# AV matmuls behind the scores of the next half step in a fused attention and FFN block

### What is the reference?

```python
# x: (8, 2048, 1024)
# B, T, C = 8, 2048, 1024; H = 16 heads of dh = 64; nc = 8 chunks of cs = 256 tokens
qkv = x @ Wqkv.T
q, k, v = heads(qkv)                       # split, then by head, then by chunk
lam = sigmoid(relu(log(pos + 1) @ Wl1.T + bl1) @ Wl2.T + bl2).T
scores = einsum('bhnqd,bhnkd->bhnqk', qc, kc) * dh ** -0.5 * lam[None, :, :, None, :]
out = einsum('bhnqk,bhnkd->bhnqd', softmax(scores), vc)
x = layernorm(x + out @ Wout.T + bout)
# FFN, one expert of 8, weighted by its router probability
probs = softmax(x @ Wr.T)
y = (gelu(x @ W1[7] + b1[7]) @ W2[7] + b2[7]) * probs[:, 7:8]
x = layernorm(x + y)
```

### What does the change do?

In the even half steps from 6 to 62, the AV matmuls of a pair are issued right behind the scores; before, they stood at the end of the odd half step before, ahead of those scores. From half step 63 on the order is as it was. On ScalarE the copy of the AV result moves from the end of the odd half step to the even one behind it, between the first two exponentials and the copy of q.

```diff
@@ tensor_program
             if 0 <= u < NU and not odd:
                 score_pair(u // 2)
+            if 6 <= i < 63 and not odd:
+                av_pair((i - 6) // 2)
             first = odd and i < 64 and i not in WO_BY_HS
 ...
             if i in WO_BY_HS and i < 65:
                 wo_unit(WO_BY_HS[i])
-            if 0 <= u - 2 < NU and (u - 2) % 2 and i < 65:
-                av_pair((u - 2) // 2)
+            if i == 63:
+                av_pair(29)
@@ scalar_program
                 exp_part(e, u, 0)
                 exp_part(e, u, 1)
+            if 6 <= i < 63 and not odd:
+                av_out(e, (i - 6) // 2)
             if odd and 0 <= u < NU:
                 exp_part(e, u, 2)
                 exp_part(e, u, 3).then_inc(sem["ex"], 1)
 ...
             if not odd and 0 <= u < NU:
                 exp_part(e, u, 2)
                 exp_part(e, u, 3).then_inc(sem["ex"], 1)
-            if 0 <= u - 2 < NU and (u - 2) % 2:
+            if i > 62 and 0 <= u - 2 < NU and (u - 2) % 2:
                 av_out(e, (u - 2) // 2)
```

### Where does the old version spend its time?

One profiled execution on the slowest core, in us unless ns is written; L12 is line 12 of the kernel. 1 busy time (PEld: TensorE's weight loads), 2 busy tenths in 40 slices (PEclk: granted clock), 3 DMA queues, 4 the chain that ended last, 5 costly groups with the idle time before them and its releaser, 6 DMA issues.

```text
span 775.2 us, 13128 instructions; the slowest of 8 cores (772.4 to 775.2 us)
## 1 busy us (share of the span) xinstructions
PE 752.1 (97%) x4207; PEld 361.7 (47%) x4284; DVE 325.4 (42%) x624; ACT 335.6 (43%) x850; POOL 216.0 (28%) x395
## 2 busy tenths in 40 slices
PE   7999999999999999999999999999999999999996
PEld 2555555545554554444444444444444444444442
DVE  3675666666666667354054400145200253100333
ACT  5677767777777676423311244200233100334010
POOL 8254876666666667330000000000000000000000
PEclk9999999999999999999999999999999999999999
DMA  8999797779766679899811200012200022100021
GB/s 156 171 162 174 139 170 125 128 138 152 146 125 132 104 151 257 255 154 292 261 55 55 81 28 0 2 55 82 81 1 1 1 84 80 55 1 1 29 81 55
DMA packets 38226, 81.76 MB, mean 105 GB/s; under 512 B 12944, under 2 KB 13072, under 8 KB 37008
## 3 DMA queue, kind: packets, MB, share of 16 engines
q0 software_dynamic: 14688, 28.84, 25.8%
q1 hardware_dynamic: 23328, 51.55, 21.6%
q10 hardware_dynamic: 144, 0.52, 0.4%
HBM read 90.60 MB, written 30.41 MB: 156 GB/s over the span
## 4 chain that ended last, share of the span: by engine, by line
PE 92%; issue 2%; DVE 2%; ACT 1%; DMA 1%; POOL 0%; DVEq 0%; ACTq 0%; POOLq 0%
PE b_ps L424 40%; PE sc_ps L424 31%; PE av_ps L424 10%; PE tr_ps L424 7%; PE tr_ps L591 3%; DMA lc_sb<-lc 1%; ACT pex L855 1%; DVE nm L968 1%; POOL pex L377 0%; PE tr_ps L441 0%; DVE pts L964 0%; DVE lamrow L983 0%; DVE lamq L988 0%; DVE lamq L986 0%; ACT x1bf L830 0%
## 5 line engine op out<-in xcount | busy, mean ns | idle before, releaser
L424 PE MATMUL sc_ps<-x1T,w1r 128*128 128x512 bf16 x750 | 167.8, 379 | 2.3 <-ACT hT L850 1.3
L850 ACT ACTIVATE hT<-sc_ps,cst_sb 128x512 bf16<-128x512 f32 x128 | 87.5, 687 | 173.2 <-PE sc_ps L424 173.1
L377 POOL TENSOR_SCALAR pex<-pex,rr 128x256 bf16<-128x256 bf16 x256 | 119.2, 481 | 105.9 <-DVE rr L939 105.7
L855 ACT ACTIVATE pex<-sc_ps,nm 128x256 bf16<-128x256 f32 x256 | 118.4, 489 | 18.1 <-DVE nm L968 16.6
L424 PE MATMUL b_ps<-xT,wqkvT 128*128 128x512 bf16 x510 | 120.7, 379 | 4.8 <-issue 4.5
L424 PEld LDWEIGHTS sc_ps<-x1T,w1r 128*128 128x128 bf16 x768 | 74.7, 98 | 90.2 <-issue 1.7
L424 PE MATMUL b_ps<-w2sb,hT 128*128 128x512 bf16 x502 | 111.3, 379 | 0.5
L1077 DVE SCALAR_TENSOR_TENSOR xres<-bbc,p,xres 128x1024 f32<-128x1024 f32 x16 | 20.5, 1280 | 155.1 <-ACT xres L899 155.1
L968 DVE TENSOR_REDUCE nm<-sc_ps 128x4 f32<-128x1024 f32 x64 | 74.9, 1211 | 11.3 <-PE sc_ps L424 10.9
L424 PEld LDWEIGHTS b_ps<-w2sb,hT 128*128 128x128 bf16 x512 | 50.0, 98 | 60.5
L424 PEld LDWEIGHTS b_ps<-xT,wqkvT 128*128 128x128 bf16 x512 | 48.4, 98 | 50.9 <-issue 1.9
(11 more groups left out here) (111 smaller groups left out, 619.0 us busy)
## 6 DMA issues: line engine op xcount, KB each, us to landing
w1img<-w POOLq DMA_DIRECT2D x32, 256.0 KB, 5.5
xres<-z1d SPq DMA_DIRECT2D x16, 512.0 KB, 3.3
out<-xres SPq DMA_DIRECT2D x32, 256.0 KB, 2.4
w1r<-w1img SPq DMA_DIRECT2D x3, 2048.0 KB, 18.7
xring<-x SPq DMA_DIRECT2D x10, 512.0 KB, 5.9
z1d<-xring SPq DMA_DIRECT2D x10, 512.0 KB, 5.5
w2img<-w POOLq DMA_DIRECT2D x20, 256.0 KB, 4.7
w2sb<-w2img SPq DMA_DIRECT2D x5, 1024.0 KB, 15.9
```

The source lines that it names most:

```text
L377: k = e.tensor_scalar(q, q, rr[:, (u % 2) * 4 + j:(u % 2) * 4 + j + 1], 1.0, ALU.mult, ALU.mult)
L424: return e.matmul(out, lhsT, rhs, start=start, stop=stop, skip_group_check=True)
L850: e.activation(hT[:, f * 512:f * 512 + 512], sc_ps[:, (n % 4) * 512:(n % 4) * 512 + 512], AF.Gelu, bias=cst[:, f:f + 1], scale=1.0).then_i ...
L855: return e.activation(pex[:, (u % 4) * 1024 + j * 256:(u % 4) * 1024 + j * 256 + 256], sc_ps[:, (u % 2) * 1024 + j * 256:(u % 2) * 1024 + ...
```

### How long did it take before?

| what | before |
|---|---|
| time, median of 3 runs | 778.22 us (777.69 to 779.69) |
| profiled execution, its own time | 776.68 us |
| its span, slowest core (2) | 775.2 us |
| spans of the 8 cores | 772.4 to 775.2 us, granted clock 0.995 to 0.998 |
| TensorE matmul busy | 752.1 us (97%) |
| ScalarE busy | 335.6 us (43%) |
| VectorE busy | 325.4 us (42%) |
| GpSimd busy | 216.0 us (28%) |

### What did the forecast say?

The prediction took TensorE to bound the stage, 9 tenths busy in every slice. 8 times 0.20 plus 8 times 0.44 is 5.1 us, of which it took 4.4 for more spare time in some pairs: 782.6 us, range 778.3 to 786.5.

### Did it help?

The edit hardly moved the run time (+0.28%).

| what | before | after |
|---|---|---|
| time, median of 20 runs each | 777.73 us | 780.14 us |
| ratio after to before | | 1.0028 (95% interval 1.002 to 1.0036) |
| span of the slowest core (2) of the profiled run | 775.2 us | 778.3 us |
| TensorE matmul busy | 752.1 us | 760.1 us |
| ScalarE busy | 335.6 us | 331.2 us |

The account below looks back on a forecast made before the run.

Parts of the forecast that it names:

- the price of the ordinary pairs: Ordinary pairs: q copy pushed back 0.59 us against 0.39 us to spare before v, so 0.20 us lost in each of 8.
- TensorE has no slack to win from the reordering: TensorE, half steps: hardly a wait, so AV behind the scores removes no work; the changed order is taken as free.
- The row maximum does not start earlier where output units run: VectorE goes from statistics (160.00 plus 0.69) straight into the row maximum, so the first two exponentials start as before.
- The q copy is late and v waits: ScalarE: the AV copy pushes the q copy back by 0.59 us; v writes the bank that the q copy empties.
- 0.44 us for each of eight layer norm pairs: Layer norm pairs: q copy ends 173.43, v starts 173.58; 0.15 us to spare against 0.59, so 0.44 lost in each.
- The last pairs have more room, and the early ones lose nothing: Last few pairs have more room; in early pairs transposes stand ahead of v, leaving 1.68 us to spare, nothing lost.
- The strongest way to the other side: ScalarE, freed of its AV wait, runs ahead; earlier scores trim 0.1 us in some 29 pairs: 775.5 us; chance faster 0.09.

### Why was the prediction right in its direction and too large by a factor of two?

The forecast was 4.4 us more, and about 2.2 us more were measured. The main cause of the measured 0.28% is the new place of the AV copy on ScalarE, between the row maximum and the q copy, and not the new order of the matmuls. With the copy moved alone the kernel took 780.23 us (ratio 1.0045, 1.0031 to 1.0058); with the matmuls moved alone it took 776.09 us (0.9994, 0.9985 to 1.0003). The whole change measured 1.0028 (1.002 to 1.0036).

The step that failed is the price of the ordinary pairs: 0.20 us each, 1.6 us for eight, where 0.14 us for all eight was measured. A pair is here two half steps; a layer norm pair also normalises 128 rows on ScalarE, an ordinary one doesn't. The sum of the pairs is the time of all 31, read from the starts of the matmuls on the slowest core.

- **TensorE has no slack to win from the reordering: right, with a small miss.** The prediction took the new matmul order as free. It gives back 1.0 us in the sum of the pairs (the same on all eight cores, though too little for the ratio to show), because AV waited for the copy of v in some pairs (1.1 us in two listed waits, and 0.14 us in three layer norm pairs that no wait list shows, as pairs of 9.36 us instead of 9.22). Behind the scores it has 0.55 us more for this. This was in the trace of before, and the prediction said that the wait wasn't there. In the first pairs the new order also costs a little: the scores, now in front, wait twice for the exponentials (0.5 us).
- **The row maximum does not start earlier where output units run: right.** In an ordinary pair of the changed kernel it starts at 161.85 us, behind statistics that began at 161.24, 1.65 us behind the first matmul of the pair, as before.
- **The q copy is late and v waits: right in the layer norm pairs.** In eight of these v starts 5.44 to 5.85 us behind the start of the pair, against 5.23 to 5.39 before, always 0.14 to 0.15 us behind the end of the q copy. With the AV copy done twice most of these pairs grew from 9.43 to 9.50 us to 10.10 to 10.17, and the kernel took 792.89 us.
- **0.20 us for each of eight ordinary pairs: this term failed.** It measured 0.14 us for all eight together (0.07 in each of two pairs, where v starts 0.25 us behind the q copy, so not for its sake), and not 1.6. The step was to take one pair's room, the time from the end of the q copy to v, for all. The pair read had 0.39 us; the other seven had 0.66 to 1.01 us. In that pair the first exponential began 1.69 us behind the row maximum, against 1.41 in the changed kernel. The other pairs could take the copy whole.
- **0.44 us for each of eight layer norm pairs: this term was mis-sized too.** It measured 1.50 us for all eight, 0.19 each. Again the pair read was the extreme: 0.15 us of room, which is a wait already, where the other seven had 0.35 to 0.43. Two simplifications nearly cancelled, by luck: the q copy ends only 0.49 us later (5.36 us into the pair, against 4.87), since the AV copy pushes by its pace in the queue (0.46 us, from 154.98 to 155.44) and not by its duration of 0.59; and the semaphore takes 0.14 us of the room of 0.35 to 0.38. That leaves 0.25 to 0.28, and v waits 0.27 us in such a pair. Part of it comes back where AV had waited for the copy of v.
- **The last pairs have more room, and the early ones lose nothing: wrong.** The prediction watched one exit of ScalarE's chain, the q copy, but the exponentials are late too. The last five pairs lost 0.91 us: 0.43 in one where the scores wait for the last exponential, 0.28 in a layer norm pair where v waits for the q copy (it had only 0.36 us of room), and 0.19 in the very last, where VectorE's reciprocal of the sums waits for the exponentials and the copy of the transposed weights, which AV needs, stands behind it. In the ten early pairs v never waits, but two wait for the exponentials (0.82 us longer together) and 0.55 us net comes back in two others; 0.28 us is lost. With the q copy put ahead of the AV copy, the kernel still took 777.98 us (1.0014, 1.0004 to 1.0024), as the scores then start 0.14 us behind the last exponential in the layer norm pairs.
- **The strongest way to the other side didn't come.** This was that ScalarE, which stood idle at the end of each pair for the AV result, would run ahead, so that the q copy isn't late, for 775.5 us (0.1 us in each of 29 pairs gives 775.3). It did stand idle, 30.5 us in 20 waits from 94 to 300 us. The change doesn't give this time away: the engine then waits as long in the same place for the statistics (31.6 us in 10 waits) and for the lambda rows (17.9 us in 12), since both depend on TensorE. The copy was free just because it stood inside such a wait.

The two halves and the whole agree in the sum of the pairs: 269.19 and 273.88 us against 270.19 before, which is -1.0 and +3.7, and 273.02 for both. What isn't settled is why the ordinary pair that the prediction read had its exponentials 0.28 us late. It is no chance of one core: all eight show it in the kernel before, and with the matmuls moved alone too.

### What carries over to other kernels?

In this kernel a small copy that stands in a wait of its engine costs nothing, and the same copy behind the event that ends this wait makes all that follows late by its full pace in the queue (0.46 to 0.49 us). Before moving one, list every exit from the chain it enters (here the q copy, the last exponential and the bank that it frees) with the room of each, over all pairs and not one: the room in one sort of pair went from 0.39 to 1.01 us. When a reordering moves work on two engines, test each half by itself; here one was worth -1.0 us and the other cost 3.7 us.

### What did the runs show of the hardware?

ScalarE copies of 128x512 from PSUM take 0.58 to 0.59 us, but the next instruction in the queue, where it waits for nothing, starts 0.46 to 0.48 us behind the start of the copy; so the pace and not the duration goes into a sum. From the end of a ScalarE instruction to the start of the matmul that waited for it passed 0.14 to 0.15 us, in the q copy and in the exponentials alike; behind an AV copy that came last it was 0.25 us in most pairs (57.55 to 57.80). The wait list left out waits of 0.27 us on TensorE, as the modelled ends of matmuls cover them: in the changed kernel it names one wait of v (0.5 us), where the starts show nine of 0.21 to 0.62 us.
